# Thirty other places in the orders of five engines: a batched two-layer transformer kernel

### What is the reference?

```python
x = L0_attn_x                                   # 16 x 512 x 128, float32
xn = layernorm(x)
x = x + gqa(xn) + ffn0(xn)                      # "A": 16 query heads, 4 key/value heads, head size 8
#   ffn0: x1 = xn + mla(rmsnorm(xn))            # "M": causal, rope, latent 64, 16 heads
#         x1 + moe(rmsnorm(x1))                 # top 1 of 4 experts, 128 -> 512 -> 128, relu
xn = layernorm(x)
x = x + mqa(xn) + swiglu(xn)                    # "B": 16 query heads, 1 key/value head; 128 -> 384 -> 128
# every attention: softmax(q @ k.T * scale) @ v over 512 positions
```

### What does the change do?

Constants in the table of times and in the engines' shifts are other ones. No instruction is added or taken away.

```diff
--- before.py
+++ after.py
@@ -117,21 +117,21 @@
 
 
 T = dict(x_load=-0.9, x_norm=-0.066, res0=1.148, x_scaled=0.46, turn_xr=0.9, m_q=1.107, split_mq=1.25, m_lat=0.995,
-         m_lat_turn=1.55, m_k=1.655, split_mk=1.85, m_v=1.95, turn_xn=2.309, a_q=2.542, split_aq=2.687, a_k=2.8,
-         a_v=3.432, split_ak=3.649, pack=0.4, pack_a=1.4,
-         nms=1.15, nmT=1.5, lag=1.986, pv_M=3.37, pv=3.265, out_copy=1.188, out_turn=0.125, o_turn=0.209, o_proj=0.382,
-         x2_norm=0.352, e0=13.6, x2_scaled=-0.691, turn_r2=-0.5, gate=-0.318, ranks=0.157, route=0.15, route_step=0.043, scatter=0.75, xp_in=1.372, xp_turn=2.669, weights=1.15, wgap=0.2, wnext=0.2, up=2.849, step=0.246, later=0.3,
+         m_lat_turn=1.55, m_k=1.763, split_mk=1.85, m_v=1.95, turn_xn=2.283, a_q=2.542, split_aq=2.687, a_k=2.8,
+         a_v=3.432, split_ak=3.649, pack=0.319, pack_a=1.414,
+         nms=1.16, nmT=1.5, lag=1.986, pv_M=3.114, pv=3.265, out_copy=1.188, out_turn=0.125, o_turn=0.222, o_proj=0.382,
+         x2_norm=0.352, e0=13.6, x2_scaled=-0.691, turn_r2=-0.5, gate=-0.318, ranks=0.157, route=0.15, route_step=0.043, scatter=0.75, xp_in=1.58, xp_turn=2.314, weights=1.15, wgap=0.209, wnext=0.2, up=2.849, step=0.248, later=0.3,
          y_out=0.25, gather=0.618, moe_added=1.272, down=0.03,
-         b0=0.12, x1_scaled=0.121, res1=0.75, turn_x1=0.513, b_q=0.801, split_bq=0.1, b_k=1.0, split_bk=0.228, b_v=1.248,
-         ff=1, ff_down=0.505)
+         b0=0.12, x1_scaled=0.177, res1=0.75, turn_x1=0.513, b_q=0.801, split_bq=0.18, b_k=1.03, split_bk=0.195, b_v=1.248,
+         ff=1, ff_down=0.358)
 
 LATE = {
     "SP": dict(shift_turn=0.067),
     "PE": dict(),
     "DVE": dict(o_proj=0.024, x1_scaled=0.022, m_lat_turn=0.0, x_scaled=-0.121, m_lat=0.0, x1_norm=0.0, x2_norm=0.0,
                 down=0.0, out_turn=0.0, gate=0.0),
-    "ACT": dict(turn=0.0, out_copy=-0.063, o_turn=0.0, x_scaled=0.0, x2_scaled=0.0, shift_turn=0.017, m_v=0.0, up=-0.013),
-    "POOL": dict(x_norm=0.106, x1_norm=0.184, x2_norm=0.042, m_lat=0.1, gate=0.1, m_q=0.134, m_k=0.05,
+    "ACT": dict(turn=-0.056, out_copy=-0.063, o_turn=0.0, x_scaled=0.0, x2_scaled=0.0, shift_turn=0.017, m_v=0.0, up=-0.013),
+    "POOL": dict(x_norm=0.106, x1_norm=0.184, x2_norm=0.042, m_lat=0.1, gate=0.1, m_q=0.069, m_k=0.05,
                  split=0.0, score_exp=0.0),
 }
```

### What did one profiled run look like?

The page is one execution under the profiler, slowest core; times in us unless marked ns, Lnnn a source line. Parts: engine busy times, 40 slices in busy tenths (PEclk is TensorE's granted clock), DMA queues, the critical chain, the costliest instruction groups (busy, mean ns, idle before and its releaser), DMA issues.

```text
span 2860.3 us, 114182 instructions
## 1 busy us (share of the span) xinstructions
PE 2632.3 (92%) x47344; PEld 1388.4 (49%) x47344; DVE 2314.5 (81%) x6003; ACT 1725.7 (60%) x3522; POOL 1017.3 (36%) x2007
## 2 busy tenths in 40 slices
PE   5969999999999999999999999999999999999968
PEld 2344454545545454454545445454554545445432
DVE  5758889798897979889797887979889797887825
ACT  1715756666575665757566574666657566574735
POOL 5234433333443333444333443333344233344110
PEclk7979999999999999999999999999999999999988
DMA  2041221303122040221304122130312204122120
GB/s 97 7 128 31 87 66 31 122 25 116 44 74 71 26 133 28 93 67 44 102 24 132 31 84 65 31 123 26 108 52 65 81 24 133 31 88 68 30 78 6
DMA packets 168021, 190.82 MB, mean 67 GB/s; under 512 B 24614, under 2 KB 150736, under 8 KB 167504
## 3 DMA queue, kind: packets, MB, share of 16 engines
q1 hardware_dynamic: 163408, 175.12, 19.6%
q0 software_dynamic: 4096, 8.40, 0.9%
HBM read 84.18 MB, written 16.25 MB: 35 GB/s over the span
## 4 chain that ended last, share of the span: by engine, by line
PE 68%; DVE 14%; DMA 5%; issue 5%; ACT 3%; POOL 3%; SPq 2%; ACTq 0%; POOLq 0%; DVEq 0%
PE bank L615 46%; PE pv L733 17%; DVE mx L963 6%; DMA wxs<-wx 4%; PE bank L621 2%; PE bank L743 2%; ACT probs L1205 2%; POOL moe L1414 1%; DVE hid L1081 1%; DVE bank L968 1%; POOL probs L1364 1%; DVE bn L838 1%; SPq L538 1%; DVE th L1104 1%; SPq L584 1%
## 5 line engine op out<-in xcount | busy, mean ns | idle before, releaser
L1205 ACT ACTIVATE probs<-bank 128x512 f32<-128x512 f32 x2688 | 1460.5, 598 | 685.3 <-PE bank L615 673.6
L963 DVE TENSOR_REDUCE mx<-bank 128x1 f32<-128x512 f32 x2048 | 1289.3, 682 | 100.1 <-PE bank L615 86.5
L968 DVE CUSTOM_DVE_ANT_0 bank<-bank,mask 128x128 f32<-128x128 f32 (+3 forms) x1024 | 480.6, 516 | 131.7 <-PE bank L615 124.3
L1364 POOL TENSOR_SCALAR_AFFINE_SELECT probs<-probs 128x256 f32<-128x256 f32 (+1 forms) x640 | 231.7, 364 | 709.2 <-ACT probs L1205 701.2
L615 PE MATMUL bank<-kp_B,qp_B 72*32 72x512 bf16 x4096 | 440.2, 390 | 12.3 <-DVE mx L963 9.2
L615 PE MATMUL bank<-kp_A,qp_A 72*32 72x512 bf16 x4096 | 415.6, 402 | 30.4 <-DVE mx L963 24.3
L615 PE MATMUL bank<-qp_B,kp_B 74*32 74x512 bf16 x4096 | 415.9, 382 | 2.9 <-ACT probs L1205 1.5
L615 PE MATMUL bank<-qp_A,kp_A 74*32 74x512 bf16 x4096 | 405.1, 380 | 7.2 <-DVE mx L963 6.2
L615 PE MATMUL bank<-kp_M,qp_M 72*32 72x128 bf16 (+3 forms) x4096 | 316.0, 312 | 30.6 <-DMA kp_M<-parts_k 22.4
L615 PE MATMUL bank<-qp_M,kp_M 74*32 74x128 bf16 (+3 forms) x4096 | 283.7, 316 | 7.2 <-DVE mx L963 4.1
L733 PE MATMUL pv<-probs,vv_B 128*32 128x512 f32 x2048 | 275.0, 594 | 0.9 <-ACT probs L1205 0.7
(11 more groups left out here) (164 smaller groups left out, 3178.5 us busy)
## 6 DMA issues: line engine op xcount, KB each, us to landing
wxs<-wx SPq DMA_DIRECT2D x112, 578.0 KB, 4.1
qp_M<-parts_q SPq DMA_DIRECT2D x144, 128.0 KB
kp_M<-parts_k SPq DMA_DIRECT2D x144, 128.0 KB
qp_A<-parts_q SPq DMA_DIRECT2D x144, 128.0 KB
qp_B<-parts_q SPq DMA_DIRECT2D x144, 128.0 KB
xp<-xq SPq DMA_DIRECT2D x16, 448.0 KB, 5.1
kp_A<-parts_k SPq DMA_DIRECT2D x144, 32.0 KB
xs<-x SPq DMA_DIRECT2D x16, 256.0 KB, 2.9
```

Of the source, the lines that this page charges most:

```text
L963: v.tensor_reduce(mx[:, g % 2, at:at + 1], s1[BANK[a, g, u]][:], AX.X, ALU.max) \
L968: v.tensor_tensor_reduce(bank[:, 0:keys], bank[:, 0:keys], mask[:, SEQ - keys:SEQ], 1.0, LOWEST, ALU.add, ALU.max, mx[:, g % 2, at:at + 1] ...
L1205: act.activation(probs[:, slot, :], s2[BANK2[a, g, u]][:], ACT.Exp).then_inc(sig[f"{a}_exp"], 1)
L1364: pool.affine_select(out=v, in_=v, compare_op=ALU.is_ge, fill=0.0, base=0, pattern=pattern, channel_multiplier=-1).then_inc(sig["M_masked" ...
```

### What were the times without the change?

| | before |
|---|---|
| median of 3 runs | 2871.52 us (2860.06 to 2873.9) |
| the profiled execution's own time | 2862.01 us |
| its span in the profile | 2860.3 us |
| TensorE matmul busy | 2632.3 us, 92% |
| VectorE busy | 2314.5 us, 81% |
| ScalarE busy | 1725.7 us, 60% |
| GpSimd busy | 1017.3 us, 36% |
| granted TensorE clock, mean | 0.96 |

### What happened to the run time?

Faster: a run takes 1.2% less time than it did.

| | before | after |
|---|---|---|
| median of 4 runs each | 2872.71 us (2860.06 to 2884.66) | 2838.91 us (2823.31 to 2845.99) |
| ratio | | 0.9878, 95% interval 0.9847 to 0.9908 |
| span of the profiled execution | 2860.3 us | 2838.3 us |
| granted TensorE clock, mean | 0.960 | 0.968 |
| span x clock | 2745.9 us | 2746.2 us |

The kernel became 34 us faster, 1.2%. The last two rows are worked out from the trace's unrounded clock: a clock of 0.960 over 2860.3 us means that 4.0% of the full clock's cycles were not granted. Between the two profiled executions the span falls by 22.0 us and this loss by 22.2 us. That is a sum over the whole span and no proof of a cause. Where the pipeline fills, the kernel is 2.4 us faster at the same loss (41.0 us in both); in the twelve batches between, 16.3 us faster at a loss 13.7 us smaller; where it drains, 3.3 us faster at a loss 8.6 us smaller.

The account below looks back on a forecast made before the run. The prediction took TensorE, busy 2632.3 of 2860.3 us, to bound the kernel, so only its idle time could move. Terms of -23 + 8 + 5 - 8 = -18 us led from 2871.5 to about 2854 us, 8 times in 10 between 2820 and 2892.

Parts of the forecast that it names:

- That is the most that new orders can win: Steady part: TensorE's five waits among the rows, 93.7 us, about 7.8 us a batch or 125 us for 16, cap the gain.
- Most of the new numbers pass no neighbour and do nothing: Whole table of times: most changed constants alter no order and have no effect; only three pass some neighbours.
- M's earlier products, -23 us: pv_M one exp tile earlier: ScalarE's sums copy starts earlier, taking half of 13.8 us and a third of 32.1 us.
- B's splits, +8 us: GpSimd splits B's queries and keys one mask later: M's last products may wait 0.5 us more a batch.
- ff_down earlier, +5 us: ff_down asked for earlier though TensorE already waits about 0.3 us a batch for its input: another 0.3 us a batch.
- The strongest way to the other side: TensorE stands still 1 us more a batch at M's earlier products and at ff_down, 32 us, half the gain: about 2888 us.
- The MoE's spacing, -8 us: Later transfer of the MoE's rows and other tile spacing take some 0.5 us a batch from waits for experts' weights.

Follow-up runs that it names:

- two halves of them: Kernel before with x1_scaled, split_bq, b_k, split_bk and ff_down moved: 2867.71 us, 0.9978; with m_k, turn_xn, pack, pack_a, nms, o_turn and two LATE shifts: 2864.23 us, 0.9972.
- up 6 back: Kernel after with only the first product of the MoE's seventh tile put back ahead of M's products: 2848.1 us, ratio 0.9882 to the kernel before.
- the rest alone: Kernel before with all of the change except pv_M and the MoE's four constants: 2863.27 us, ratio 0.9939.
- only up 6 later: Kernel before with only the first product of the MoE's seventh tile moved 0.024 units later, behind M's products: 2859.87 us, ratio 0.9923.

### Why was the prediction right in direction and short by half in size?

- **The main cause.** TensorE stood still for less time, and it ran less of the time at half clock. Over twelve like batches the kernel gained 16.3 us: 7.5 us less idle (105.7 to 98.2 us) and 8.8 us less busy for the same matmuls. Among the pauses of these batches the waits for the experts' weights fell most, from 24.5 to 12.6 us; those for masks rose from 19.5 to 26.7 us. The time lost at half clock fell from 39.3 to 25.6 us, all of it in the 59 us of a batch in which the MoE, the layer norm and B's projections meet two attentions (58.99 to 58.07 us). The other 6 us were won where the next batch's MoE begins (55.98 to 55.48 us); no clock was lost there in either kernel, so that part isn't the clock's. Nor does the gain need it: the kernel with M's earlier products (pv_M) alone put back took 2841.9 us against 2875.82, a gain of the same size, with 39.3 us lost in its twelve batches, as in the kernel before, and 91.7 us of idle time. No single move carries the gain. Built up in this order, the moves outside M's products and the MoE bring 0.6% (with them alone the kernel took 2863.27 us against 2881.05), the MoE's four constants another 0.4% (2841.9 against 2875.82 us with both, ratio 0.9895), and M's earlier products at most 0.2% (whole change 0.9878), within the intervals.

- **The sum came near by luck in part.** A forecast of -18 us stood on four terms, -23, +8, +5 and -8. The first and largest was not there, the second had another cause, the third was no cost; only the fourth held in kind, at more than its size.

- **"That is the most that new orders can win": waits of 7.8 us a batch.** As a bound it held, but the sum priced a removed wait at its own length. All pauses of the twelve batches fell by 8.2 us and their time by 16.3 us, twice that. The time lost at half clock was no term of the sum; it fell by 22 us in the profiled executions. Part of the distance between 18 us forecast and 34 measured lies there. How large a part stays open: the kernel with pv_M put back gained as much with 9 us less lost in the mean of its runs (113.0 against 122.0 us).

- **"Most of the new numbers pass no neighbour and do nothing": not so.** On TensorE the products for M's and B's keys, the turn of the MoE's rows and the output turns pass steps as well. The moves outside M's products and the MoE bring 0.6%, of which ff_down and x1_scaled by themselves bring 0.1%, within the interval.

- **M's earlier products, -23 us: wrong.** They were to halve the latent transposes' wait of 13.8 us and to take a third of VectorE's 32.1 us. The first stayed (15.2 us), the second is 29.6 us. ScalarE's wait for the sums did fall, from 114.2 to 66.8 us, but TensorE's waits did not follow it. With pv_M alone put back to 3.37 the kernel took 2841.9 us, a ratio of 0.9895 against 0.9878.

- **B's splits, +8 us: size right by luck, cause wrong.** Only the queries' split passes a mask; the keys' split keeps its place among them. The waits for masks grew by 7.3 us in 2080 us, but not for the split: with B's splits moved and M's products alone put back to their old place they are 19.5 us, as before. The old wait of 1.4 to 2.1 us a batch comes where GpSimd issues the MoE's gathers between masks, about 1 us each. GpSimd's timeline of the kernel after shows them (`DMA_INDIRECT`), ahead of M's products that waited until 728.14 for 1.86 us:

```profile
725.37 1.02 POOL L1414 DMA_INDIRECT moe<-yq,row_at_i  x1 [0.98 <-issue]
726.70 0.96 POOL L1414 DMA_INDIRECT moe<-yq,row_at_i  x1 [0.30 <-issue]
727.66 0.42 POOL L1364 TENSOR_SCALAR_AFFINE_SELECT probs<-probs 128x256 f32<-128x256 f32 x1
728.25 0.94 POOL L1414 DMA_INDIRECT moe<-yq,row_at_i  x1 [0.16 <-issue]
```

  This wait became shorter, 1.4 us a batch in the mean instead of 1.6. The growth is two new waits of 0.33 and 0.40 us in every batch, 8 to 13 us behind B's output product, which come with M's earlier products and go with them.

- **ff_down earlier, +5 us: wrong.** ff_down, the last 96 matmuls of the feed-forward, was expected to stand still a little longer for its input, hf. The waits for hf, 3.4 us, went away instead, though not by ff_down's move: with it and x1_scaled (B's normalised input) alone moved they stay, with all of B's constants they go. What the prediction missed is that M's earlier products, with the MoE's new step, would pass an unmoved ff_down. Its 96 matmuls are what TensorE does while GpSimd splits B's keys, ahead of the last mask, in the kernel before as in the one after. With ff_down alone put back in the kernel after, they stand behind M's last products; the kernel took 2886.51 us, a ratio of 1.0043, slower than before the change. The waits for masks rose by 25.5 us in 2080 us. Between the profiled executions the twelve batches became 30.1 us longer, with 18.6 us more of pauses and 10.2 us more lost at half clock. ff_down is not a gain of its own: with it and x1_scaled alone the ratio is 0.9989.

- **The strongest way to the other side** was 1 us more a batch at M's earlier products and at ff_down, 32 us. M's earlier products without ff_down's move cost just that: with pv_M and the MoE's constants alone the kernel took 2913.37 us against 2881.05. But the standing still is all at M's products, 25.5 us more in 2080 us; at ff_down it is not (3.9 us for hf instead of 3.4). The number is right by luck, and one of the two places.

- **The MoE's spacing, -8 us: right in kind, small in size.** The waits for weights fell by 12.3 us in 2080 us, about 16 us over 16 batches, and the constants are worth 0.4%, some 13 us. Not all of the fall is theirs: with the moves outside the MoE and M's products alone these waits come to 15.7 us, and with the MoE's constants on top to 12.2 us.

- **What stays open.** Which of the moves outside the MoE and M's products bring their 0.6%: two halves of them came to 0.9978 and 0.9972, each with an interval that reaches 1. Nor is it shown which pause makes the clock fall: over the twelve batches of all eleven profiled kernels, those in which the MoE's seventh tile waited over 0.7 us for its weights lost 3.8 us at half clock in the part behind it and those without lost 3.3 us, so that wait alone doesn't decide it.

### What carries over to other kernels?

Where the fullest engine walks a fixed order, look not only at what each step waits for but at what stands in front of it: a block of work with its inputs long ready (here 2.8 us of matmuls) is worth most right before the step whose input comes late from another engine. Before a step is moved, see which such block it passes. Moves of this kind don't add up: M's earlier products with the MoE's constants cost 1.2% alone and were part of a gain of 1.2% with the others, and the place of the MoE's seventh tile was worth 0.8% in the old order and nothing that could be told from zero in the new, so try them together and in both orders. Don't price a removed pause of TensorE by its own length alone: here the time fell by twice as much.

### What did the runs show of the hardware?

The granted clock goes along with most of the spread between runs of one kernel. Four runs of the kernel after had spans of 2821.6, 2836.0, 2838.3 and 2844.2 us at clocks of 0.972, 0.966, 0.968 and 0.963: span times clock is 2739.0 to 2747.5 us, a spread of 9 us where the spans spread over 23. In the mean of the timed runs, kernel by kernel (the four runs of the kernel after were made apart from the others):

| kernel | runs | span, us | span x clock | lost at half clock |
|---|---|---|---|---|
| before (first chip of the experiments) | 16 | 2879.2 | 2749.8 | 129.4 |
| before (second chip: pv_M back, ff_down back) | 23 | 2872.5 | 2750.4 | 122.0 |
| after | 4 | 2835.0 | 2742.2 | 92.9 |
| up 6 back | 4 | 2845.3 | 2749.3 | 96.0 |
| the rest alone | 10 | 2860.3 | 2741.9 | 118.4 |
| pv_M back | 9 | 2839.6 | 2726.7 | 113.0 |
| ff_down back | 10 | 2884.9 | 2772.7 | 112.2 |
| pv_M and the MoE alone | 4 | 2911.3 | 2781.0 | 130.3 |
| only up 6 later | 7 | 2858.1 | 2740.5 | 117.6 |

The kernel with pv_M back has less to wait for (7.5 us of pauses a batch, against 7.8 in the kernel after) and a span times clock lower by 15 us, and yet isn't faster: it loses 20 us more at half clock. How much TensorE stands still and how long its clock is down are two sums that don't move together. Their prices can only be estimated: a straight-line fit of the length of the twelve batches over the eleven profiled kernels gives about 1.5 us for each us of pauses and 0.8 us for each us lost at half clock, and misses single kernels by up to 5 us. In the kernel before a pause of 2.09 us was followed by a stretch of 4.5 us at a mean clock of 0.62; in the kernel after a pause of 1.86 us by one of 8.5 us at 0.60:

```profile
728.00:736.50 8.50, 8.36 (x88) 4.20 (x92) 5.72 (x10) 3.60 (x7) 4.16 (x11) 0.60 0.10 27
```
